# Latent attention's tables and queries, and the order of projections and values in the delta rounds

### What does this kernel compute?

```python
x = x + delta_rule(_layernorm(x))               # 16 key heads, 32 value heads, width 128, conv of 4 taps
x = x + _L0_xattn_ref(_layernorm(x), ctx_512)   # 16 heads over 1601 latent rows of width 64
...                                             # MLP, causal attention, cross attention, experts

# inside delta_rule
qkvz = hidden_states @ W_qkvz
mixed = jax.nn.silu(conv(mixed))                # q, k, v
M = where(strict, b * exp(diff) * (k @ k.T), 0)
A = where(incl, scale * exp(diff) * (q @ k.T), 0)
Tinv = solve_triangular(I + M, I, lower=True)
u0 = Tinv @ (b * v);  w = Tinv @ (b * exp(G) * k);  kd = exp(G[-1:] - G) * k

# _L0_xattn_ref
q_hk = (hidden_q @ Wq.T).reshape(b, s, H, K)
q_big = einsum('bshk,hkq->bshq', q_hk, w_kc_q)
kv_rope = kv_c * cos[None] + _rotate_half(kv_c) * sin[None]
q_r = einsum('bshq,hqr->bhsr', q_big, W_qr)
k_r = einsum('bld,hdr->bhlr', kv_rope, W_kr)
attn = softmax(einsum('bhsr,bhlr->bhsl', q_r, k_r), axis=-1)
ctx_c = einsum('bhsl,bld->bhsd', attn, kv_rope)
out = einsum('bhsd,hkd->bshk', ctx_c, w_kc_kv).reshape(b, s, H * K) @ Wo.T
```

### Which lines change?

Two things are done at once. In the latent attention, the tables are fetched near the end of the delta block into the first weight part of the pool, once the folding no longer reads it; three of the eight pairs of queries are made before the loop, and one more in each of the units 0 to 4; the copy of the rotated keys to the other rows goes from ScalarE to GpSimd; the turned keys are made after the first scores. In the delta rounds, the front's order becomes `v`, `k`, projection 0, swap 0, projection 1, swap 1, projections 2 and 3 (before: `k`, `v`, both swaps, four projections), and the values are scaled out of PSUM by ScalarE, with 16 activations a round, where VectorE did it with four instructions.

```diff
-    FRONT = [("kk", c) for c in range(C)] + [("qk", c) for c in range(C)] + [("k",)]
+    FRONT = [("kk", c) for c in range(C)] + [("qk", c) for c in range(C)]
+    V_ACT = 4
...
-    FRONT += [("v", g) for g in range(4)] + [("n", c) for c in range(C)] + PJ[:2] + [("pad", 0)] + PJ[2:4]
+    FRONT += [("v", g) for g in range(4)] + [("k",), PJ[0], ("n", 0), PJ[1], ("n", 1), PJ[2], PJ[3], ("pad", 0)]
...
+                fold.load_tables(sp)
...
-                    for c in range(C):
+                    def swapped(c):
                         bank = take(("n", c), e, e)
...
+                    for c in range(C):
+                        if not last_round(e):
+                            project(e + 1, PJ[c:c + 1])
+                        else:
+                            folded(c)
+                        swapped(c)
                     if not last_round(e):
-                        project(e + 1, PJ[:4])
-                    else:
-                        folded(0)
-                        folded(1)
+                        project(e + 1, PJ[2:4])
...
+                def values(e):
+                    act.wait_ge(ph.sem, ph.after(e, "nk"))
+                    for g, (h, c) in list(enumerate(GS))[:V_ACT]:
+                        act.wait_ge(pm.sem, pm.after(e, ("v", g)))
+                        for j in range(J):
+                            last = nc.scalar.activation(vp[:, h, C * j + c, :], m.bank[:, bank_of(("v", g)), P * j:P * j + P],
+                                                        ACT.Copy, scale=nk[:, C * j + c:C * j + c + 1])
+                        last.then_inc(am.sem, 1)
...
+                    swapped(0)
                     src = bank(("k",))
                     for h in range(GR):
                         t.tensor_tensor(kd[:, h], src, E[:, 2 * h, :, P - 1:P].to_broadcast([P, 4, P]),
                                         ALU.mult).then_inc(vm.sem, 1)
-                    for g, (h, c) in enumerate(GS):
+                    swapped(1)
+                    for g, (h, c) in list(enumerate(GS))[V_ACT:]:
                         t.tensor_tensor(vp[:, h, c::C, :], bank(("v", g)), cols(nk[:, c::C]), ALU.mult).then_inc(vm.sem, 1)
...
+    def load_tables(self, eng):
+
+        eng.wait_ge(self.s_b, PAIRS - 1)
+        eng.dma_start(self.tables, self.d["mla_turned"]).then_inc(self.tables_loaded, 16)
...
+    EARLY_PAIRS = 3
+    QUERY_BANKS = [4, 5, 4, 5] + [7] * (PAIRS - 4)
...
+        for n in range(EARLY_PAIRS):
+            queries(n)
+        pe.wait_ge(s_kt, 1)
         pe.wait_ge(s_kh, 2)
-        pe.wait_ge(s_tk, 1)
+        pe.wait_ge(s_qc, 1)
...
         for u in range(UNITS + 1):
             if u < UNITS:
                 scores(u)
+            if u == 0:
+                turned_keys()
+            if EARLY_PAIRS + u < PAIRS:
+                queries(EARLY_PAIRS + u)
             if u > PER:
                 context((u - PER - 1) // PER, SLICES[(u - PER - 1) % PER])
...
+            if EARLY_PAIRS + u < PAIRS:
+                query_copy(EARLY_PAIRS + u)
...
-        dve.wait_ge(s_kin, 16)
+        dve.wait_ge(fold.tables_loaded, 16)
...
     def gpsimd(pool):
+        pool.wait_ge(s_kt, 1)
+        nc.gpsimd.tensor_copy(rot[0:L, HALF:LEN], rot[L:2 * L, HALF:LEN]).then_inc(s_kh, 1)
+        pool.wait_ge(s_kh, 2)
```

More of the change, by code:

```diff
@@ L457, in delta_rounds @@
     FOLD_A = dict(enumerate([PJ[0], PJ[2]] + [FILL[l] for l in range(1, TOP)] + [("z", 1)]))
-    FOLD_B = dict(enumerate([PJ[3]] + [("pad", l) for l in range(1, TOP)] + [("z", 2), ("sr",), ("z", 3)], 1))
+    FOLD_B = dict(enumerate([PJ[1]] + [("pad", l) for l in range(1, TOP)] + [("z", 2), ("sr",), ("z", 3)], 1))
     assert list(FOLD_A) == list(range(fold.PAIRS)) and list(FOLD_B) == list(range(1, fold.STEPS))
@@ L471, in delta_rounds @@
     V += [("a", h, c) for c in range(C) for h in range(GR)]
-    V += [("x0", c) for c in range(C)] + [("kd", h) for h in range(GR)] + [("v", g) for g in range(4)]
+    V += [("x0", 0)] + [("kd", h) for h in range(GR)] + [("x0", 1)] + [("v", g) for g in range(V_ACT, 4)]
     V_AHEAD = ["ss"] + [("e", g) for g in range(4)]
@@ L480, in delta_rounds @@
     V += [(n, 1, h) for h in range(GR) for n in ("r2", "ms")] + [("x+", q) for q in range(4)]
-    A = [("y", l, c) for l in range(TOP) for c in range(C)]
+    A = [("v", g) for g in range(V_ACT)] + [("y", l, c) for l in range(TOP) for c in range(C)]
     A.insert(A.index(("y", 4, 0)), "zs")
@@ L508, in reader @@
             return vm, ("kd", 1)
+        if n == "v" and job[1] < V_ACT:
+            return am, job
         if n in ("kk", "qk"):
@@ L786, in front @@
                         last.then_inc(pm.sem, 1)
[L787 to L790, removed]
                     for g, (h, c) in enumerate(GS):
@@ L798, in front @@
                         last.then_inc(pm.sem, 1)
-                    for c in range(C):
+                    bank = take(("k",), e, e)
+                    for j in range(J):
+                        last = nc.tensor.transpose(m.bank[:, bank, P * j:P * j + P], k[:, j, 0:P], m.ident[:, 0, :])
+                    last.then_inc(pm.sem, 1)
+                    def swapped(c):
                         bank = take(("n", c), e, e)
@@ L1128, in rest @@
                         silu(e + 1, 1 - s, 3)
-                rounds(act, lambda e, s: None, project, rest, gates_ahead)
+                rounds(act, lambda e, s: values(e), project, rest, gates_ahead)
                 for t in range(C):
@@ L1384 @@
 TALL = 2 * (KW + D + L + D)
+TABLE = (CONTEXT + 1) // 2
 class LatentFold:
@@ L1405, in __init__ @@
         self.s_w = [m.sem(f"fold_w{n}") for n in range(self.SLOTS)]
+        self.tables = parts[0][:, 0:4 * TABLE].rearrange("p (a n) -> p a n", a=4)
+        self.tables_loaded = nc.alloc_semaphore(name="mla_tables_loaded")
+        assert 4 * TABLE <= at
+    def load_tables(self, eng):
+        eng.wait_ge(self.s_b, PAIRS - 1)
+        eng.dma_start(self.tables, self.d["mla_turned"]).then_inc(self.tables_loaded, 16)
     def low_part(self, at, width, i):
@@ L1500, in latent_attention @@
     SLICES = [range(0, 4), range(4, 7), range(7, 10), range(10, LT)]
-    (s_kin, s_kc, s_ks, s_kt, s_kh, s_tt, s_tk, s_q, s_qc,
+    (s_kc, s_ks, s_kt, s_kh, s_tt, s_tk, s_q, s_qc,
      s_sc, s_nh, s_nm, s_ex, s_tot, s_rc, s_pn, s_tr, s_pa, s_pd, s_pv, s_ctc, s_y, s_x) = (
         m.sem(f"mla_{n}") for n in (
-            "kin kc ks kt kh tt tk q qc "
+            "kc ks kt kh tt tk q qc "
             "sc nh nm ex tot rc pn tr pa pd pv ctc y x").split())
@@ L1508, in latent_attention @@
     for name, dims in (("rot", (LEN,)), ("prob", (2, LEN)), ("q2", (HEADS, SEQ)), ("kv", (LT, L)), ("nh", (2, 2)), ("nm", (2,)),
-                       ("ss", (2, 3)), ("tot", (2,)), ("rec", (2,)), ("turned", (4, (LEN + 1) // 2)), ("cT", (PAIRS, SEQ))):
+                       ("ss", (2, 3)), ("tot", (2,)), ("rec", (2,)), ("cT", (PAIRS, SEQ))):
         parts[name] = room.part(at, *dims)
@@ L1512, in latent_attention @@
     assert at <= LATENT_END
-    rot, prob, q2, kv, nh, nm, ss, tot, rec, turned, cT = parts.values()
-    key, cosT, sw, sinT = (turned[:, n] for n in range(4))
+    rot, prob, q2, kv, nh, nm, ss, tot, rec, cT = parts.values()
+    key, cosT, sw, sinT = (fold.tables[:, n] for n in range(4))
     wfold, wouts = fold.wfold, fold.wouts
@@ L1519, in latent_attention @@
     assert 2 * LT * PER * P <= sum(POOL.values()) - POOL["wz"]
-    def sync(sp):
-        sp.dma_start(turned, d["mla_turned"]).then_inc(s_kin, 16)
+    EARLY_PAIRS = 3
+    QUERY_BANKS = [4, 5, 4, 5] + [7] * (PAIRS - 4)
     def finished(sp):
@@ L1527, in tensor, with queries @@
     def tensor(pe):
-        for n in range(PAIRS):
-            if n >= 2:
-                pe.wait_ge(s_qc, n - 1)
+        def queries(n):
+            bank = QUERY_BANKS[n]
+            if bank == 7:
+                pe.wait_ge(s_tk, 1)
+            if bank in QUERY_BANKS[:n]:
+                pe.wait_ge(s_qc, n - QUERY_BANKS[:n][::-1].index(bank))
             for h in range(2):
                 for k in range(KD):
-                    last = nc.tensor.matmul(m.bank[:, 4 + n % 2, SEQ * h:SEQ * h + SEQ],
+                    last = nc.tensor.matmul(m.bank[:, bank, SEQ * h:SEQ * h + SEQ],
                                             wfold[:, n, k, h].rearrange("p a n -> p (a n)"), m.xnT[:, k, :],
@@ L1536, in tensor, with turned_keys @@
             last.then_inc(s_q, 1)
[L1537 to L1545, removed]
+        def turned_keys():
+            for lt in range(LT):
+                k = min(P, LEN - P * lt)
+                last = nc.tensor.transpose(m.bank[0:k, 6 + lt // 8, L * (lt % 8):L * (lt % 8) + L],
+                                           rot[0:L, P * lt:P * lt + k], m.ident[0:L, 0, 0:L])
+            last.then_inc(s_tt, 1)
+        for n in range(EARLY_PAIRS):
+            queries(n)
+        pe.wait_ge(s_kt, 1)
         pe.wait_ge(s_kh, 2)
-        pe.wait_ge(s_tk, 1)
+        pe.wait_ge(s_qc, 1)
```

(26 more changed lines are left out.)

### What does the profiler show before the change?

How to read it: one execution, slowest core, us unless ns; L and a number is a source line. 1 busy time by engine, 2 the same in 40 slices (tenths; PEclk the granted TensorE clock), 3 DMA queues, 4 the chain that set the end, 5 groups by cost and what they waited for, 6 DMA issues and landing times. The chain is left out here.

```text
span 758.3 us, 16533 instructions; the slowest of 8 cores (739.4 to 758.3 us)
## 1 busy us (share of the span) xinstructions
PE 664.3 (88%) x6856; PEld 510.1 (67%) x6856; DVE 435.9 (57%) x889; ACT 323.8 (43%) x741; POOL 176.8 (23%) x165
## 2 busy tenths in 40 slices
PE   4968899888988889898968699999999997968998
PEld 3856787767867787687956356555657884645675
DVE  1896778687987777753632666666662224342111
ACT  3924644255415733242212666666662214252121
POOL 1040008200550028100430233333331002132121
PEclk9979999999999999996988999999999999889999
DMA  7340110303020303141019200000000790001700
GB/s 207 102 136 2 46 70 1 114 4 114 1 114 2 104 2 106 52 154 53 1 40 372 74 1 1 2 1 1 2 1 1 254 423 14 1 1 50 262 1 7
DMA packets 13129, 54.85 MB, mean 72 GB/s; under 512 B 2496, under 2 KB 7232, under 8 KB 8832
## 3 DMA queue, kind: packets, MB, share of 16 engines
q1 hardware_dynamic: 12624, 53.45, 20.1%
q10 hardware_dynamic: 432, 0.34, 0.2%
HBM read 53.61 MB, written 0.13 MB: 71 GB/s over the span
## 5 line engine op out<-in xcount | busy, mean ns | idle before, releaser
L1729 POOL TENSOR_SCALAR room<-room 128x1601 f32<-128x1601 f32 x32 | 51.2, 1601 | 128.3 <-DVE room L1718 128.3
L1697 DVE TENSOR_REDUCE room<-bank 128x1 f32<-128x800 f32 x64 | 60.5, 987 | 8.7 <-PE bank L1556 8.4
L765 PE MATMUL bank<-xnT,pool 128*128 128x256 f32 x256 | 62.9, 400 | 1.8 <-DVE dn_AT L1255 1.8
L1180 POOL TENSOR_TENSOR dn_R<-dn_vp,dn_ks 128x512 f32<-128x512 f32 x8 | 10.0, 1269 | 232.3 <-DVE dn_ks L1338 232.3
L1556 PE MATMUL bank<-room 64*128 64x400 f32 (+1 forms) x256 | 55.6, 539 | 3.5 <-ACT room L1650 2.6
L765 PEld LDWEIGHTS bank<-xnT,pool 128*128 128x128 f32 x256 | 49.2, 199 | 11.0 <-issue 3.1
L1650 ACT ACTIVATE room<-bank,room 128x800 f32<-128x800 f32 x32 | 29.7, 929 | 53.2 <-DVE room L1700 53.2
L1017 ACT ACTIVATE pool<-bank 128x512 f32<-128x512 f32 x32 | 18.5, 592 | 78.9 <-PE bank L765 65.9
L1584 PE MATMUL bank<-pool,room 128*64 128x256 f32 (+1 forms) x364 | 45.5, 386 | 2.4 <-ACT room L1665 2.4
L1571 PE MATMUL bank<-ident,room 128*128 128x128 f32 x384 | 47.1, 273 | 0.0
L1571 PEld LDWEIGHTS bank<-ident,room 128*128 128x128 f32 x384 | 44.5, 145 | 0.1
(11 more groups left out here) (305 smaller groups left out, 1433.1 us busy)
## 6 DMA issues: line engine op xcount, KB each, us to landing
pool<-in_m_w SPq DMA_DIRECT2D x12, 1152.0 KB, 9.3
pool<-in_dn_w SPq DMA_DIRECT2D x3, 2048.0 KB, 9.3
pool<-in_mla_tall SPq DMA_DIRECT2D x8, 704.0 KB, 5.4
room<-in_m_w SPq DMA_DIRECT2D x4, 1152.0 KB, 29.1
pool<-in_dn_wz SPq DMA_DIRECT2D x4, 1024.0 KB, 9.0
dn_wo<-in_dn_wo SPq DMA_DIRECT2D x4, 1024.0 KB, 5.1
pool<-in_dn_w SPq DMA_DIRECT2D x2, 1024.0 KB, 13.4
pool<-in_mla_low SPq DMA_DIRECT2D x8, 224.0 KB, 3.7
```

What stands on the lines that cost most here:

```text
L765: last = nc.tensor.matmul(m.bank[:, bank, SEQ * a:SEQ * a + SEQ], w[:, k, 2 * hf + a, HW * ch:HW * ch + HW], m.xnT[:, k, :], start=(k == 0 ...
L1697: nc.vector.tensor_reduce(nh[:, u % 2, half:half + 1], m.bank[:, 2 * half:2 * half + 2, 0:width], mybir.AxisListType.XY, ALU.max, negate=T ...
L1729: nc.gpsimd.tensor_scalar(prob[:, u % 2, :], prob[:, u % 2, :], rec[:, u % 2:u % 2 + 1], 1.0, ALU.mult, ALU.mult).then_inc(s_pn, 1)
```

### How long did it take before?

| what | value |
|---|---|
| median of 3 runs | 764.93 us (761.08 to 765.54) |
| the profiled execution, its own time | 760.38 us |
| its span (slowest core, 2) | 758.3 us; all cores 739.4 to 758.3 us |
| busy PE / DVE / ACT / POOL | 664.3 / 435.9 / 323.8 / 176.8 us |
| granted clock of the cores | 0.957 to 0.981 |
| the largest parts of the chain that ended last | PE 20%, issue 8%, DVE 8%, ACT 8% of the span |
| the fetch of the latent tables on that chain (in_mla_turned) | 1% |

### What was predicted before the run?

TensorE was taken to carry the kernel where the change acts, with holes in both entries. From 764.9 us, 12 for the latent entry and 5.5 for the round fronts were subtracted, giving about 747 us, range 741 to 756.

### What happened to the run time?

New time over old: 0.9684, so faster.

The kernel with the change takes 740.05 us (median of 4 runs, 737.18 to 753.45), the kernel before 764.32 us in the same comparison: a ratio of 0.9684, with an interval of 0.9629 to 0.9738, so 20 to 28 us less. Some executions of any kernel here run a few per cent longer, with a lower clock on one die; the ratios leave them out, so a ratio can differ from the quotient of the medians.

A forecast was written before the change was run, and what follows sets the result against it.

The forecast's parts named there:

- the entry to the latent stage: Latent entry: rotation beside three query pairs starts scores 14.6 us earlier; 2.5 us returns in the loop, net about 12 us.
- the rounds' term: Delta round fronts: the first projection fills the swap's wait, 1.5 us a round, 5.5 us over three rounds and the last.
- the last round's front: Front of the last delta round, with folding products there: its gain is included in the 5.5 us for all rounds.
- the holes: TensorE's idle gaps: first scores at 416.62 though the third pair was being copied at 401.87; swap waits 1.51 us in round fronts.
- The sum: Whole kernel: 764.9 less 12 us for the latent entry and 5.5 us for the round fronts, about 747 us.
- first scores 14.6 us earlier: Latent entry: with tables fetched in the last delta round, first scores start near 402 instead of 416.62.
- The loop was charged 2.5 us: First units of the latent loop: five query pairs move in, mostly fit, and cost 0.5 us a unit.
- the values on ScalarE: Delta rounds: 16 small activations a round, at most 0.43 us each, fit in 13 idle microseconds of ScalarE.
- the rival: Delta rounds: ScalarE becomes the chain, 6.8 us of activations delay raw copies, 27 us lost, about 780 us; chance of slower 0.04.

### Why was the prediction wrong in size and right in direction?

The forecast was 747 us (741 to 756) from two terms, 12 us for the entry to the latent stage and 5.5 for the fronts of the delta rounds. The kernel took 740.05 instead of 764.32 us, one microsecond past the lower bound. The main cause of the gain is the latent part: made alone it gave a ratio of 0.9858, 10.8 us, because the first scores came 7.7 us after the first query instead of 19.4 on the mean core. The rounds' part made alone gave 0.9883, 9 us. The step that failed is the size of the rounds' term, above all of the last round's front: about 1 us was forecast there and 3.8 came.

**Right: the holes and what fills them.** The forecast said that the fetch of the tables would leave the path, that the first scores would follow the third pair of queries some 8 us after the block opens, and that a projection would fill the wait before the swap. All three are in the trace after: the rotation starts together with the queries, the scores start as the third pair ends, and the swap waits 0.15 us instead of 1.51.

**Not asked by the forecast: what each half of the latent part does alone.** The sum let the rotation run beside three pairs and charged the other five to the loop, as one term. The early fetch alone gave 0.9967 (0.9927 to 1.0007), since eight pairs of queries still stood before the scores. With the rounds' part in place, the queries moved but the tables fetched late gave 753.6 us, where the rounds' part alone had 753.26; the entry fell from 18.9 to 13.2 us on the mean core, and the loop took back 3.0 of that. Both halves together bring the entry from 19.4 to 7.7 us. Most of what either half gives hangs on the other.

**Two sizes in the entry that partly offset each other.** The forecast had the first scores 14.6 us earlier. That was read from core 2, whose table fetch took 10.3 us and whose entry of 22.9 us was the longest; the mean entry was 19.4 us and shrank by 11.8. The loop was charged 2.5 us for five pairs of queries and lengthened by about 1 (151.6 to 152.7 us): a unit with a pair takes 4.89 us where it took 4.5, so most of the pair's 1.9 us on TensorE fits.

**Wrong: the last round's front.** The term for the rounds was too small, above all its share for the last one: 1.5 us for each of three rounds and about 1 for the last, 5.5 in all. The three rounds gave 1.4 each at their fronts, as forecast. The last gave 3.8 us, 14.5 to 10.7. There the jobs between the swaps and the turns are the folding steps, and the second of them had to wait for VectorE's values, which held its bank, as the timeline of core 0 before shows (line 1434 is the first matmul of a folding step, line 1438 the next):

```profile
303.21 2.48 DVE L1267 TENSOR_TENSOR dn_vp<-bank,dn_nk 128x512 f32<-128x512 f32 x4
...
304.54 0.34 PE L1434 MATMUL bank<-pool 128*64 128x64 f32 x4 [1.87 <-DVE dn_vp L1267]
...
304.71 1.03 PE L1438 MATMUL bank<-pool 128*64 128x256 f32 x4
```

In the timeline of core 2 after, the values are ScalarE's, and the second folding step follows the first swap at once:

```profile
296.98 4.23 ACT L1044 ACTIVATE dn_vp<-bank,dn_nk 128x128 f32<-128x128 f32 x16 [7.00 <-PE bank L795]
...
299.85 0.70 PE L806 MATMUL bank<-dn_w,dn_swap 128*128 128x256 f32 x2
...
300.48 0.34 PE L1462 MATMUL bank<-pool 128*64 128x64 f32 x4
...
300.64 0.60 PE L1466 MATMUL bank<-pool 128*64 128x256 f32 x4
```

With the old order kept and only the values on ScalarE, the last front took 11.5 us and the other three were as before. So the values on ScalarE, which the forecast only treated as a risk, are worth about 3 us in the last round, and the order the rest. Some 1.9 of the 3 us are the wait itself. Most of the rest is the slower stretch behind it: on core 0 before, the granted clock from 304.5 to 308.4 was 0.56, and the four matmuls after the wait took 1.03 us, where they take 0.60 after the change at a granted clock of 1.00.

**Right: the rival did not come.** The forecast's strongest counter was that a round's 16 activations, priced at 6.8 us, would put ScalarE on the path and delay its copies of the projections out of PSUM. They took 4.24 us together, about 0.27 each where the price had been 0.43, and were done before the second projection began.

**What stays open.** On a core, the rounds shrank by 7.9 us (mean of 341.9 in the kernels with the old fronts and values, 334.0 in those with the new), the entry by 11.5 (19.2 with late tables and all queries ahead of the scores, 7.6 with the whole latent part), and the loop grew by about 1: some 18 to 19 us. Single executions scatter: the kernel before has 339.1 us of rounds and the profiled run of the change 335.4, only 3.7 less. But the medians of the four fronts add up to 65.6 us before and 57.8 after, which gives the 7.9 again within 0.1 us. The time of the slowest core fell by 24 (20 to 28). Part of the difference is that the cores which were last also had the longest entry: before, the four longest spans (748.5 to 758.3 us) were the four cores with the longest entries (19.9 to 22.9 us, 20.9 in the mean), and in both other kernels that fetch the tables late the four longest spans are again the four longest entries. After, the entries lie between 7.0 and 8.4 on all cores. By an estimate from these numbers a late core gains about 1.5 us more than the mean one, some 20 us in all, the lower end of the interval. The remainder, a few microseconds, was not isolated; the two parts measured apart come to a ratio of 0.974 and the whole, measured twice, to 0.968 and 0.969.

### What carries over to other kernels?

A wait that ends last hides the one that would end next: before pricing the removal of a fetch, look at what else stands before its consumer in the order of every engine; half of a two-part change may then give next to nothing. When work is moved off an engine, go through all its readers, in the round that differs from the others too: what counts is whose bank or buffer comes free earlier, not how busy the engine was. On several cores, read a wait from all of them and not only from the slowest, whose long wait can be part of the reason why it is the slowest.

### What did the runs show of the hardware?

**A wait can cost TensorE more than its length.** With the queries moved and the tables fetched late, 5.93 us of idle on core 2 were followed by matmuls at nearly twice their time (3.04 instead of 1.62 us for eight) and a granted clock of 0.65 over some 14 us; the loop was 2.7 us longer on the mean core than in the whole change. The Trainium skill, in "TensorE: Matmul & The Clock Gate", section "Part 1: The HAM clock gate", says that the throttled state is the default and that activity releases it; this trace agrees, with 0.65 after the idle stretch and 1.00 in the same stretch of the kernel that did not wait.

**The last round has two lengths, and they go with the clock.** Windows of 10 us in the last round, whole change, core 2 (length, busy time of PE, PEld, DVE, ACT, POOL, granted clock, DMA share, GB/s):

```profile
330.00:340.00 10.00, 8.12 (x162) 6.75 (x158) 3.25 (x6) 2.06 (x6) 0.00 (x0) 0.71 0.29 98
340.00:350.00 10.00, 9.45 (x103) 9.17 (x103) 4.78 (x11) 3.34 (x8) 0.00 (x0) 0.50 0.01 2
```

and of the second run of the same kernel, core 1:

```profile
330.00:340.00 10.00, 8.85 (x221) 7.82 (x221) 4.57 (x10) 3.80 (x13) 0.00 (x0) 1.00 0.29 98
340.00:350.00 10.00, 9.11 (x113) 8.68 (x110) 5.77 (x11) 4.93 (x10) 0.00 (x0) 1.00 0.01 2
```

At 0.50 TensorE ran at 1.2 GHz for a whole window, after one in which it was busy for 8.12 of 10 us. The lower level lasted 17.1 us, although TensorE was busy for 9.45 of the 10 us of the second window. The fall had a wait in front of it. On core 2 of the first run the clock fell at 334.2, near the end of this one:

```profile
334.46 0.69 PE L864 MATMUL bank<-dn_Ec 64*64 64x64 f32 x13 [1.60 <-issue]
```

On all ten cores of the two runs whose clock fell in the middle of the last round, TensorE had sat idle for 1.5 to 3.7 us, and the fall came within that wait or at most 2 us after it; one core with a wait of 2.3 us kept its clock. What the wait is for stays open: the profile names nothing that ended it. In that second run the last round, from the first key product to the first query, took 82.9 to 84.7 us on the four cores that kept a granted clock of 0.99 or 1.00 and 90.0 to 91.8 on the four that had 0.90 or 0.91, with the same instructions and fronts equal to 0.01 us. These 5 to 9 us fall on other cores from one execution to the next and weigh as much as the whole change of the rounds; they are enough to hide a front that is 5 us shorter in the time of the slowest core.

**The same fetch takes 6.5 to 10.3 us.** The 1602 KB of tables, fetched by eight cores at their own moments beside the weights of the later layers, landed after 6.5 us on cores 0 and 5 and after 10.3 on core 2. In each pair of neighbours (0 and 1, 2 and 3, 4 and 5, 6 and 7) it was short on one (6.5 to 6.7 us) and long on the other (8.9 to 10.3), and the long one was the core whose delta block ended later, counted from each core's own start. Both other kernels that fetch late show the same in all four pairs (6.2 to 7.1 and 8.4 to 9.6 us). Why is not shown.
